# Strips before the sums, a first copy in two steps, and spectra moved in 42 transfers

## What was changed

In the convolution the strips of unit u + 1 are issued before the sums of step u. In the last stage the first copy of a chunk to the upper half of `Y` is made in two instructions, rows 0 to 27 and rows 28 to 31; the first waits for part 6 of the mix-down of chunk c - 2, the second for part 7, and TensorE signals each part. The three copies of spectra to `ufreq1` to `ufreq3` become 24, 12 and 6 transfers, one for each chunk from the third on, each issued when the products of the chunk before are done, and after the zero fills on GpSimd.

```diff
--- before.py
+++ after.py
@@ -524,7 +524,7 @@
                     pool.wait_ge(x_in, 16 * B)
                     pool.wait_ge(gnorm, 1)
 
-                    for u in range(UNITS):
+                    def strips(u):
 
                         b, hp, wp = u // 4, u // 2 % 2, u % 2
                         if u >= 2:
@@ -534,6 +534,11 @@
                             src = bass.AP(X, at, [[B * T, P], [8, n], [2 * IMG, 32], [2, cols]])
                             nc.gpsimd.tensor_scalar(strip[:, u % 2, first:first + n, 3:35, col:col + cols], src, dstat[:, 2, b:b + 1],
                                                     dstat[:, 4, b:b + 1], ALU.mult, ALU.add).then_inc(strip_ready, 1)
+
+                    strips(0)
+                    for u in range(UNITS):
+                        if u + 1 < UNITS:
+                            strips(u + 1)
 
                         pool.wait_ge(raw_in, 32 * (u + 1))
                         if u:
@@ -1513,6 +1518,8 @@
             UNITS = 8
             PARTS = 8
 
+            COPIES = (0, 24, 12, 6)
+
             class Group:
                 def __init__(self, n, chunk, item, loads):
                     self.n = n
@@ -1555,7 +1562,7 @@
                             sp.wait_ge(u_zero, 2)
                         if first and g.n:
                             sp.wait_ge(f_zero, g.n)
-                            sp.wait_ge(u_taken[g.n - 1], 16)
+                            sp.wait_ge(u_taken[g.n - 1], 16 * COPIES[g.n])
                         U = area16[:, s * g.slot:s * g.slot + g.bins * PIECE].rearrange("p (w z) -> p w z", z=PIECE)
                         run = g.segs * VK * 2
                         Fs = F[:, g.n, s].rearrange("p (w z) -> p w z", z=run)
@@ -1600,16 +1607,11 @@
                     def load_matrices(g):
                         for c in range(4):
                             if g.n:
-                                pool.wait_ge(m_used, 8 + 4 * (g.chunk - 1) + c + 1)
+                                pool.wait_ge(m_used, 16 + PARTS * (g.chunk - 1) + 2 * (c + 1))
                             cut = slice(c * NK // 2, (c + 1) * NK // 2)
                             pool.dma_start(M[:, :, cut].rearrange("p h m c -> p h (m c)"), mats16[g.set, :, :, c * (NK // 2 * P):(c + 1) * (NK // 2 * P)]).then_inc(m_in[c], 16)
 
                     load_matrices(groups[0])
-
-                    for n in range(1, len(GROUPS)):
-                        width = groups[n].pieces * PIECE
-                        pool.dma_start(bass.AP(ufreq_of[n].tensor, 0, [[width, 4 * BINS], [1, width]]),
-                                       bass.AP(ufreq.tensor, U_HL - width, [[U_HL, 4 * BINS], [1, width]])).then_inc(u_taken[n - 1], 16)
 
 
                     for n in range(1, len(GROUPS)):
@@ -1618,6 +1620,17 @@
                     nc.gpsimd.memset(slots[:, :, 1], 0.0).then_inc(u_zero, 1)
                     pool.wait_ge(u_zero, 1)
                     nc.gpsimd.memset(slots[96:P, :, 0], 0.0).then_inc(u_zero, 1)
+
+
+                    turn = 2
+                    for n in range(1, len(GROUPS)):
+                        width = groups[n].pieces * PIECE
+                        rows = 4 * BINS // COPIES[n]
+                        for part in range(COPIES[n]):
+                            pool.wait_ge(c_mm, UNITS * turn)
+                            turn += 1
+                            pool.dma_start(bass.AP(ufreq_of[n].tensor, part * rows * width, [[width, rows], [1, width]]),
+                                           bass.AP(ufreq.tensor, part * rows * U_HL + U_HL - width, [[U_HL, rows], [1, width]])).then_inc(u_taken[n - 1], 16)
                     for g in groups:
                         if g.n < 3:
                             load_matrices(groups[g.n + 1])
@@ -1635,7 +1648,7 @@
 
                 @block.tensor
                 def _(pe):
-                    pe.sem_inc(m_used, 8)
+                    pe.sem_inc(m_used, 16)
 
                     def conv(g, j, s, u):
 
@@ -1678,8 +1691,7 @@
                                                         bass.AP(Y, first, [[8 * YP, P], [across, 2], [XS, 2], [2, XS // 2]]),
                                                         start=(kq == 0 and not mh and not yh), stop=(kq == 2 * NK - 1 and mh == 1),
                                                         skip_group_check=True)
-                        if part % 2:
-                            last.then_inc(m_used, 1)
+                        last.then_inc(m_used, 1)
 
                     def transposes(g, x):
                         if x == 0:
@@ -1728,12 +1740,18 @@
                                 transposes(g, x + 1)
                             inverse(g, x)
 
-                def filtered(s, half, u):
+                def filtered(s, half, u, rows=slice(0, 2 * NK)):
 
                     par, wg = u % 2, u // 2
                     per = XS // 4
                     src = psC[:, par].rearrange("p (x z) -> p z x", z=2 * NK)
-                    return Y[:, s, half, par, :, wg * per:(wg + 1) * per], src
+                    return Y[:, s, half, par, rows, wg * per:(wg + 1) * per], src[:, rows]
+
+
+
+                KEPT = 2 * NK // PARTS
+                STEPS_OF = [(slice(0, 2 * NK - KEPT), slice(2 * NK - KEPT, 2 * NK))] + [(slice(0, 2 * NK),)] * (UNITS - 1)
+                HI = UNITS + 1
 
                 @block.scalar
                 def _(act):
@@ -1742,14 +1760,15 @@
                     def filtered_out(g, j, s, u):
                         c = g.chunk + 2 * j + s
                         act.wait_ge(c_mm, UNITS * c + u + 1)
-                        if u == 0:
-                            act.wait_ge(m_used, 4 * c + 4)
-                        dst, src = filtered(s, 0, u)
-                        nc.scalar.activation(dst, src, ACT.Copy, scale=scales[:, 0:1]).then_inc(y_hi, 1)
+                        for n, rows in enumerate(STEPS_OF[u]):
+                            if u == 0:
+                                act.wait_ge(m_used, PARTS * (c + 1) - 1 + n)
+                            dst, src = filtered(s, 0, u, rows)
+                            nc.scalar.activation(dst, src, ACT.Copy, scale=scales[:, 0:1]).then_inc(y_hi, 1)
 
                     def mixed_out(g, j, s):
                         c = g.chunk + 2 * j + s
-                        act.wait_ge(m_used, 8 + 4 * c + 4)
+                        act.wait_ge(m_used, 16 + PARTS * (c + 1))
                         n = B * g.segs
                         src = psZ[:, s, 0:COLS].rearrange("p (o r w x) -> p o w x r", o=2, w=g.bins, r=2)
                         for po in range(2):
@@ -1786,7 +1805,7 @@
 
                     def filtered_out(g, j, s, u):
                         c = g.chunk + 2 * j + s
-                        dve.wait_ge(y_hi, UNITS * c + u + 1)
+                        dve.wait_ge(y_hi, HI * c + u + 2)
                         low, src = filtered(s, 1, u)
                         high, _ = filtered(s, 0, u)
                         nc.vector.scalar_tensor_tensor(out=low, in0=src, scalar=scales[:, 0:1], in1=high, op0=ALU.mult,
```

## What the kernel has to compute

```python
x = x + conv(_gn(x), w_reduce, b_reduce, w_span, b_span)  # involution, 7x7, dilation 2, made from x
t = _to_tokens(x)                                         # B=4, T=4096, C=128
t = t + attn(_ln_t(t), w_qkv, w_proj, b_proj)             # 4 heads, windows of 64, causal
t = t + ffn(_ln_t(t), sigma, phi, M_u, M_phi_plus, M_phi_minus, log_weights, gumbel)

def _conv_ref(x, w_reduce, b_reduce, w_span, b_span):
    red = einsum('bchw,oc->bohw', x, w_reduce) + b_reduce[None, :, None, None]
    ker = einsum('bohw,ko->bkhw', red, w_span) + b_span[None, :, None, None]
    ker = ker.reshape(B, G, K * K, H, W)
    patches = ...                                         # 49 dilated shifts of padded x
    return einsum('bgckhw,bgkhw->bgchw', patches, ker)

def _stu(u, sigma, phi, Mu, Mpp, Mpm):                    # 16 spectral filters
    Vf, Uf_p, Uf_m = rfft(phi), rfft(u), rfft(u * sgn)
    U_plus = irfft(Vf * Uf_p);  U_minus = irfft(Vf * Uf_m) * sgn
    s = sigma ** 0.25
    out = einsum('btkd,k,kde->bte', U_plus, s, Mpp) + einsum('btkd,k,kde->bte', U_minus, s, Mpm)
    return out + sum(shift(u, i) @ Mu[i] for i in range(3))

for i, frac in enumerate((1, 2, 4, 8)):                   # four experts, on T/frac tokens
    outs.append(pad(_stu(x[:, :T // frac], sigma, phi, M_u[i], M_phi_plus[i], M_phi_minus[i])))
return sum(stack(outs) * gate_weights)
```

## The kernel as it stood

| what | before |
|---|---|
| time, median of three | 2952.1 us |
| profiled execution: its own time / span | 2950.39 us / 2948.7 us |
| busy: TensorE matmul, VectorE, ScalarE, GpSimd | 2453.0, 1717.4, 1418.0, 464.9 us |
| granted TensorE clock, mean of the span | 0.934 |
| granted clock in 240 to 244, 244 to 248, 248 to 252, 252 to 256 us (convolution) | 0.89, 0.50, 0.50, 0.83 |
| granted clock in 1260 to 1300 us (start of the last stage) | 0.50 |
| DMA share and rate in 1260 to 1280 us | 1.05, 326 GB/s |
| DMA share and rate in 1480 to 1560 us | 0.34, 68 GB/s |
| strips of one unit on GpSimd, three instructions | 3.45 us |
| median time to landing of the copies of 12288, 6144, 3072 KB | 58.5, 79.2, 88.3 us |
| TensorE idle ahead of line 1657 until VectorE's copy, 1710 to 2948 us | 64.0 us in 84 waits |

### Profiler output for the unedited kernel

How to read it: one execution, slowest core, us unless ns; L and a number is a source line. 1 busy time by engine, 2 the same in 40 slices (tenths; PEclk the granted TensorE clock), 3 DMA queues, 4 the chain that set the end, 5 groups by cost and what they waited for, 6 DMA issues and landing times.

```text
span 2948.7 us, 79061 instructions
## 1 busy us (share of the span) xinstructions
PE 2453.0 (83%) x34045; PEld 1960.0 (66%) x34045; DVE 1717.4 (58%) x2320; ACT 1418.0 (48%) x1738; POOL 464.9 (16%) x429
## 2 busy tenths in 40 slices
PE   2277777776899589838999999999999999899898
PEld 1266656664666444327777778778788888788787
DVE  4645544567778833425666666664466664564664
ACT  1022222246676603525666665664466664564563
POOL 1433333320232008720000000000100000000000
PEclk9588888989999999959999999999999999899999
DMA  5011111103600027994333333334333334444121
GB/s 193 26 32 32 31 32 45 32 24 103 160 3 3 3 99 283 330 317 129 64 73 73 73 71 65 70 73 108 111 56 63 63 62 95 67 56 85 32 28 36
DMA packets 172841, 243.45 MB, mean 83 GB/s; under 512 B 45685, under 2 KB 109527, under 8 KB 169879
## 3 DMA queue, kind: packets, MB, share of 16 engines
q1 hardware_dynamic: 160807, 184.70, 27.7%
q0 software_dynamic: 11824, 55.58, 5.5%
HBM read 176.21 MB, written 105.07 MB: 95 GB/s over the span
## 4 chain that ended last, share of the span: by engine, by line
PE 45%; DVE 5%; ACT 4%; DMA 3%; SPq 1%; issue 0%; POOL 0%; DVEq 0%; POOLq 0%
PE psZ L1677 31%; PE psC L1657 11%; DVE Y L1792 4%; ACT Y L1748 4%; PE psZ L1702 3%; DMA area<-ufreq 2%; PE psT L1691 1%; DMA xo<-spill 1%; SPq L1570 0%; SPq L1567 0%; SPq L1568 0%; POOL area L1632 0%; POOL out_x L1628 0%; ACT zT L1765 0%; ACT area L1757 0%
## 5 line engine op out<-in xcount | busy, mean ns | idle before, releaser
L1792 DVE SCALAR_TENSOR_TENSOR Y<-psC,scales,Y 128x1024 f16<-128x1024 f32 x768 | 976.4, 1283 | 557.6 <-ACT Y L1748 557.6
L1677 PE MATMUL psZ<-Y,M 128*128 128x256 f16 x9216 | 1170.6, 275 | 0.0
L1748 ACT ACTIVATE Y<-psC,scales 128x1024 f16<-128x1024 f32 x768 | 844.9, 1113 | 646.9 <-PE psC L1657 452.1
L1677 PEld LDWEIGHTS psZ<-Y,M 128*128 128x128 f16 x9216 | 868.1, 96 | 149.6
L1657 PE MATMUL psC<-F,area 128*128 128x64 f16 (+2 forms) x6144 | 482.6, 223 | 152.2 <-DVE Y L1792 86.2
L1657 PEld LDWEIGHTS psC<-F,area 128*128 128x128 f16 (+1 forms) x6144 | 364.4, 99 | 220.7 <-DVE Y L1792 115.6
L665 ACT ACTIVATE win<-psX 100x1024 f32<-100x1024 f32 x128 | 131.1, 1024 | 221.6 <-PE psX L605 221.6
L1605 POOL DMA_DIRECT2D M<-mats x16 | 11.5, 720 | 1362.7 <-PE psZ L1677 1344.4
L776 DVE COPY wide<-psW 100x1024 f32<-100x1024 f32 x128 | 152.3, 1220 | 42.9 <-PE psW L593 41.6
L605 PE MATMUL psX<-weights,strip 128*100 128x128 f32 x1024 | 147.3, 291 | 24.3 <-issue 14.6
L768 DVE SCALAR_TENSOR_TENSOR red<-psW,bred_n,red 32x1024 f16<-32x1024 f32 x16 | 20.5, 1281 | 218.3 <-ACT red L659 218.3
(11 more groups left out here) (222 smaller groups left out, 2377.0 us busy)
## 6 DMA issues: line engine op xcount, KB each, us to landing
area<-ufreq SPq DMA_DIRECT2D x84, 512.0 KB
ufreq<-shared SPq DMA_DIRECT2D x48, 512.0 KB, 5.6
area<-ufreq SPq DMA_DIRECT2D x168, 128.0 KB
filt_rows<-filt SPq DMA_DIRECT2D x12, 1152.0 KB
F<-filt_rows SPq DMA_DIRECT2D x48, 288.0 KB
ufreq<-ufreq POOLq DMA_DIRECT2D x1, 12288.0 KB, 58.5
X<-in_x SPq DMA_DIRECT2D x4, 2048.0 KB, 15.1
mats<-mt SPq DMA_DIRECT2D x16, 512.0 KB, 3.3
```

Source lines behind the costliest of these rows:

```text
L1677: last = nc.tensor.matmul(psZ[:, s, 0:COLS], M[:, mh, kq], bass.AP(Y, first, [[8 * YP, P], [across, 2], [XS, 2], [2, XS // 2]]), start=(kq ...
L1748: nc.scalar.activation(dst, src, ACT.Copy, scale=scales[:, 0:1]).then_inc(y_hi, 1)
L1792: nc.vector.scalar_tensor_tensor(out=low, in0=src, scalar=scales[:, 0:1], in1=high, op0=ALU.mult, op1=ALU.subtract).then_inc(y_lo, 1)
```

## On the chip

Run time went down by 6.2%.

The changed kernel took 2767.2 us (median of four, 2765.8 to 2769.47) against 2951.8 us, a ratio of 0.9377 with a 95% interval of 0.9364 to 0.9390. That is 184.6 us less; the forecast was 228 us less. The profiled execution has a span of 2765.3 us and a mean granted clock of 0.954.

A forecast was written before the change was run, and what follows sets the result against it. The prediction took TensorE to bound the kernel in both places, through its standstills. Strips 125, start of the last stage 48 and first copy 55 sum to 228 us: 2952 - 228 = 2724 us, between 2688 and 2768.

The forecast's parts named there:

- the strips: Convolution: strips issued ahead of GpSimd's sums end TensorE's waits at line 582; 100 us of waits plus 25 us of clock.
- 100 us of waits: Convolution: of 109.7 us in 16 TensorE waits for strips, only the very first should stay; counted as 100 us.
- 25 us of clock: Convolution: each wait ends with the clock at 0.50 until about 5 us after; full clock saves some 2 us each.
- The start of the last stage: Three large copies share queues with first loads; cutting them shortens TensorE's three waits by 44 us, plus 4 us for clock.
- the 7 us off the first wait: Start of last stage: the first wait, 21.67 us, keeps over half its length as loads must land; 7 us gained.
- the 4 us for the clock: Start of last stage: 4 us taken for the clock, beside 44 us of shortened or removed waits.
- The first copy: Each chunk's start: VectorE ends about 0.75 us earlier, closing TensorE's 0.72 us wait; 63 us over 88 chunks, 55 taken.
- The small transfers: Last stage: 42 transfers carry 21 MB over some 600 us, queues busy to 0.4; loads should still be in time.
- The feared slowdown: Last stage: each small transfer holds up its neighbouring load by 11.15 us, 42 times, 468 us; about 3190 us; slower: 0.03.

## Afterwards

### Why the prediction was right in direction, and 43 us too high in gain

**The main cause.** TensorE bounds the kernel in both stages, and the change removes three kinds of standstill of it. With only the strips of the next unit moved ahead of GpSimd's sums the kernel took 2863.7 us against 2950.7 us, 87.0 us less. With only the first copy of each chunk made in two steps it took 2887.3 us, 63.4 us less. With only the three large copies cut into 42 transfers it took 2912.6 us, 38.1 us less. The three sum to 188.5 us, and the whole change brought 184.6 us, so the parts hardly touch each other.

The forecast was 228 us less, which is 2724 us, between 2688 and 2768. The 2767.2 us lie inside this range, but by 0.8 us and at its slow end, and one of the four runs took 2769.47 us: that the range held was luck. What held is the direction and which three standstills go; two sizes did not, and one of them, the strips, makes up most of the miss.

**The strips, forecast at 125 us, measured at 87 us: the term that failed.** The forecast had two parts, 100 us of waits and 25 us of clock.

- The waits. They were taken from "109.7 us in 16 waits", of which only the very first was to stay. But that was the idle time of two queues of TensorE added up: 87.5 us in 13 waits on the matmul queue and 22.2 us in 3 waits on the weight-load queue, and those 3 were the same standstills seen a second time, at 542, 574 and 606 us. Of the 13, the one of 4.9 us ahead of the first unit stayed. The other 12 were 82.6 us, and all of that went to 0.0. Three of the 15 later units never waited for strips. The second unit found them ready. In two others TensorE stood 7.01 and 7.25 us with no releaser in the profile shortly before, and the strips were there when it came to them; those two standstills are still there, at 6.60 and 6.51 us.
- The clock. Each wait ended with the granted clock at 0.50, and the forecast took 2 us of lost time from that. But what mostly ran at the half clock were the reductions from the strip (eight matmul records a unit), and they took almost the same time at either level. The timeline of the kernel before shows one such case:

```profile
215.66 3.93 PE L582 MATMUL psW<-strip,wrT 128*96 128x256 f32 x8 [7.30 <-POOL strip L535]
219.41 1.05 PE L605 MATMUL psX<-weights,strip 128*100 128x128 f32 x8
```

  And that of the changed kernel, the same two units:

```profile
175.29 3.85 PE L587 MATMUL psW<-strip,wrT 128*96 128x256 f32 x8
...
199.73 3.86 PE L587 MATMUL psW<-strip,wrT 128*96 128x256 f32 x8
```

  The reductions took 3.93 us after the wait, and 3.85 us in the changed kernel at a granted clock of 1.00. The eight transposes behind them already took 1.05 us here, their time at the full clock; over the 12 units they took 1.05 to 1.89 us. From the reductions of one unit to those of the next it was 32.50 us before (183.16 to 215.66) and is 24.44 us now (175.29 to 199.73), 8.06 us less, of which 7.30 us are the wait. From the second unit to the last it was 454.9 us before and is 364.9 us now, 90.0 us less, of which 82.6 us are the waits. So the clock was worth at most 7.4 us in 12 units, 0.6 us each and not 2 us, and TensorE's busy time over the stage fell by 7.5 us.

**The start of the last stage, forecast at 48 us, measured at 38.1 us.** That the waits of 26.41 and 11.15 us for loads would go was right, and so was the reason: with the three copies left whole but issued one by one from the third chunk on, waits of 24.42 and 10.37 us came back, and the kernel took 33.7 us more than with all parts. One step that failed is the 7 us off the first wait: it was 21.67 us, and is 22.53 us, and it stayed at 21.54 us with the large copies alone cut up. That part was charged to the large copies, but it belongs to the loads of the first group's matrices. With these issued behind GpSimd's zero fills the wait fell to 15.34 us. The other is the 4 us for the clock: the two waits that went were 37.6 us, and the transfers alone brought 38.1 us. In both kernels the granted clock was 0.50 throughout the first chunk, also where the waits behind it are gone (1182 to 1198 us in the changed one).

The Trainium skill says in "DMA: Bandwidth & Descriptors", section "Queues, rings and completion order", that each DMA engine takes turns between the queues that have work for it, packet by packet. By that rule a load on SyncE's queue has to share with everything GpSimd has queued. The traces fit: with the three whole copies issued later the DMA share was 0.99 and 0.98 in the 40 us around the wait of 24.42 us. The turns themselves show in no trace here.

**The first copy, forecast at 55 us, measured at 63.4 us.** The mechanism was right: the large first step hides behind the last part of the mix-down, the small one leaves 0.40 us until VectorE starts instead of 1.15 us, and the wait of 0.72 us at each chunk closes. With this part alone 87 waits and 61.6 us went. The size was off because 8 us were held back from the 63 us that the rows gave, for a residue that did not come.

**The small transfers** were expected to cost nothing, and cost nothing: with them alone the chunks kept their pace of 15.32 us. Half of them landed within 4.3 us, long before the next one is issued, a chunk later. The feared slowdown, each of them holding up a load by 11 us, did not show in any trace.

Of the 43 us between forecast and result, the strips explain 38 and the start of the stage 10 (7 for the first wait, the rest for the clock), while the first copy gives 8 back. The remaining 4 us are the difference between the sum of the parts and the whole, about as large as the spread of single runs.

### What to carry to other kernels

Read a wait queue by queue: a total over an instruction's matmul and weight-load rows can hold the same standstill twice. Then look at every iteration: some may not wait at all. A half clock costs only what runs under it and is bound by it, so look up the same instruction at both levels before you price it. And a large copy that is needed late is better cut and paced by the work it runs beside. Here a later start alone moved the collision and did not remove it.

### What the runs showed of the hardware

- The fp32 reductions of one unit from the strip (eight matmul records of 256 columns) took 3.93 us at a granted clock of 0.50 (1.2 GHz) and 3.85 us at 1.00 (2.4 GHz), while eight fp32 transposes took 1.95 us and 1.06 us. The reductions read the strip with a step of 380 elements between neighbours. The Trainium skill says in "SBUF — State Buffer", section "Door 1: The DMA port swizzle", that SBUF is read in lines of 16 bytes and that each access that crosses to a new line pays for it; that fits, but no run here changed the step, so the cause stays open.
- TensorE stood 6.5 to 7.3 us where two of the loop's iterations meet, with no releaser in the profile, in the kernel before and after. Its cause stays open.
- Three whole copies (12288, 6144 and 3072 KB), issued a chunk or more apart, kept the DMA engines at 0.98 to 1.00 for some 60 us, and TensorE waited 24.42 us for a load that is otherwise there in time. With the same bytes in 42 pieces, one each chunk, TensorE had no gap in this stretch:

```profile
1600.00:1700.00 100.00, 100.00 (x880) 83.95 (x879) 69.96 (x55) 66.60 (x77) 3.49 (x7) 1.00 0.50 112
```

  It is the changed kernel's 1600 to 1700 us, with a DMA share of 0.50.
